# Who rounds the feed-forward weights in a gated cross-attention kernel: VectorE or GpSimd

## The diff under test

The three VectorE passes over each piece in the last 16 periods go. GpSimd does them instead, as the last thing in its period, with a one-column copy of the scale ahead of them and the last pass split in a subtraction and a copy to bfloat16. GpSimd also waits once for the scales at the middle. The magnitude sums of the first half stay where they were.

```diff
--- before.py
+++ after.py
@@ -104,7 +104,7 @@
         w_part = sb("w_part", [128, WP])
         w_sums = sb("w_sums", [128, B])
         w_sum = sb("w_sum", [128, 2])
-        w_cols = sb("w_cols", [128, B])
+        w_cols, w_now = sb("w_cols", [128, B]), sb("w_now", [128, 1])
         head_col, head_one = sb("head_col", [128, 2]), sb("head_one", [128, 2])
         gates_in = sb("gates_in", [128, 2])
         live_b = sb("live_b", [B, NBLK], I32)
@@ -487,6 +487,23 @@
                     pool.sem_inc(met_pool, 1)
                     ffn_round(pool, h, f_out)
 
+                def weights(b):
+                    at_ = (b - B // 2) * WP
+                    column = slice(b, b + 1) if isinstance(b, int) else bass.ds(b, 1)
+                    piece = slice(at_, at_ + WP) if isinstance(b, int) else bass.ds(at_, WP)
+                    pool.tensor_copy(w_now[:], w_cols[:, column]).then_inc(own_w, 1)
+                    pool.wait_ge(own_w, 1)
+                    pool.wait_ge(a_w, 16 * (b + 1) + ONE)
+                    pool.sem_inc(met_pool, 1)
+                    pool.tensor_scalar(w_part[:], w_part[:], w_now[:], ROUND, ALU.mult, ALU.add).then_inc(own_w, 1)
+                    pool.wait_ge(own_w, 2)
+                    pool.tensor_scalar(w_part[:], w_part[:], ROUND - 1.0, ROUND + 1.0, ALU.max, ALU.min).then_inc(own_w, 1)
+                    pool.wait_ge(own_w, 3)
+                    pool.tensor_scalar(w_part[:], w_part[:], -ROUND, 1.0, ALU.add, ALU.mult).then_inc(own_w, 1)
+                    pool.wait_ge(own_w, 4)
+                    pool.tensor_copy(w_q[:, piece], w_part[:]).then_inc(a_wuse, 1)
+                    pool.sem_clear(own_w)
+
                 def period(b, j, t, late):
                     ffn = not isinstance(b, int) or b >= 1
                     if ffn:
@@ -501,8 +518,13 @@
                     if ffn:
                         for h in range(2):
                             rounded(b - 1, h)
-
-                batches(pool, period, lambda: None, 1)
+                    if late:
+                        weights(b)
+
+                def middle():
+                    pool.wait_ge(a_wmean, 4 + ONE)
+
+                batches(pool, period, middle, 1)
 
                 def slow(b, n):
                     split_y(B + n, 0)
@@ -784,21 +806,10 @@
                     dve.wait_ge(f_xc, 2 * q + h + 1)
                     ffn_peak(dve, h, f_max)
 
-                def weights(b, late):
+                def weights(b):
                     dve.wait_ge(a_w, 16 * (b + 1) + ONE)
-                    if not late:
-                        dve.tensor_reduce(w_sums[:, bass.ds(b, 1)], w_part[:], AX.X, ALU.add,
-                                          apply_absolute_value=True).then_inc(a_wuse, 1)
-                        return
-                    at_ = (b - B // 2) * WP
-                    scale = w_cols[:, b:b + 1] if isinstance(b, int) else w_cols[:, bass.ds(b, 1)]
-                    out_ = w_q[:, at_:at_ + WP] if isinstance(b, int) else w_q[:, bass.ds(at_, WP)]
-                    dve.tensor_scalar(w_part[:], w_part[:], scale, ROUND, ALU.mult, ALU.add).then_inc(own_w, 1)
-                    dve.wait_ge(own_w, 1)
-                    dve.tensor_scalar(w_part[:], w_part[:], ROUND - 1.0, ROUND + 1.0, ALU.max, ALU.min).then_inc(own_w, 1)
-                    dve.wait_ge(own_w, 2)
-                    dve.tensor_scalar(out_, w_part[:], ROUND, 1.0, ALU.subtract, ALU.mult).then_inc(a_wuse, 1)
-                    dve.sem_clear(own_w)
+                    dve.tensor_reduce(w_sums[:, bass.ds(b, 1)], w_part[:], AX.X, ALU.add,
+                                      apply_absolute_value=True).then_inc(a_wuse, 1)
 
                 moments(last, 0, 32 + ONE)
                 dve.wait_ge(a_mask, 32)
@@ -845,7 +856,8 @@
                     heads_out(last, b, 1)
                     if more_pairs(t, 1):
                         moments(last, t + 1, 32 * (t + 2) + ONE)
-                    weights(b, late)
+                    if not late:
+                        weights(b)
                     k_half(m, 0, 1, 1)
                     v_chunk(m, 0, 1, 3)
                     if more_pairs(t, 1):
```

## The computation

```python
# attention, 16 heads of 32, pad_mask over the query rows
q = (x @ Wq.T).reshape(B, N, H, d).transpose(0, 2, 1, 3)
kv = (y @ Wkv.T).reshape(B, N2, 2, H, d).transpose(2, 0, 3, 1, 4)
attn = jnp.einsum('bhnd,bhmd->bhnm', q * scale, k)
attn = jnp.where(pad_mask[:, None, :, None], attn, jnp.float32(-1000000000.0))
attn = jax.nn.softmax(attn, axis=-1)
out = jnp.einsum('bhnm,bhmd->bhnd', attn, v)
# feed-forward
def weight_quant(w):
    scale = 1.0 / jnp.clip(jnp.mean(jnp.abs(w)), 1e-05)
    q = jnp.clip(jnp.round(w * scale), -1.0, 1.0) / scale
    return w + jax.lax.stop_gradient(q - w)
def bitlinear(x, w, b):
    xq = act_quant(rmsnorm(x))
    wq = weight_quant(w)
    return jnp.einsum('bsd,fd->bsf', xq, wq) + b
# the whole
x = x + jnp.tanh(g_xattn[0]) * attention(layernorm(x), ctx_768, mask, Wq, Wkv)
x = x + jnp.tanh(g_ffn[0]) * feed_forward(layernorm(x), w1, b1, w2, b2)
```

## Where the time went without the edit

| what | value |
|---|---|
| median of 3 runs | 2009.47 us (2008.81 to 2011.82) |
| profiled execution, its time | 2010.51 us |
| profiled execution, its span | 2008.7 us |
| TensorE busy | 1901.0 us (95%) |
| VectorE busy | 1291.0 us (64%) |
| ScalarE busy | 1000.9 us (50%) |
| GpSimd busy | 689.5 us (34%) |
| mean granted TensorE clock | 0.982 |

### Profiler output for the unedited kernel

One profiled execution on the slowest core, in us unless ns is written; L12 is line 12 of the kernel. 1 busy time (PEld: TensorE's weight loads), 2 busy tenths in 40 slices (PEclk: granted clock), 3 DMA queues, 4 the chain that ended last, 5 costly groups with the idle time before them and its releaser, 6 DMA issues. The chain is left out here.

```text
span 2008.7 us, 40361 instructions
## 1 busy us (share of the span) xinstructions
PE 1901.0 (95%) x13922; PEld 1474.0 (73%) x13923; DVE 1291.0 (64%) x2199; ACT 1000.9 (50%) x1639; POOL 689.5 (34%) x1011
## 2 busy tenths in 40 slices
PE   6999999999999999999999999999984999999998
PEld 6888888888888887787878787878772555555554
DVE  3556565565656655666656565666564888888885
ACT  3444444444444443433334343334333888888886
POOL 1134453333435434343434343434331422222222
PEclk9999999999999999999999999999997999999999
DMA  4122222223322222222222232322114222222221
GB/s 146 49 79 73 68 79 73 73 81 95 91 68 72 68 86 69 74 68 72 68 72 78 62 98 55 104 64 81 45 46 126 80 80 79 78 83 82 83 79 43
DMA packets 83693, 154.17 MB, mean 77 GB/s; under 512 B 9726, under 2 KB 24062, under 8 KB 83510
## 3 DMA queue, kind: packets, MB, share of 16 engines
q1 hardware_dynamic: 83310, 153.24, 25.3%
q10 hardware_dynamic: 328, 0.25, 0.0%
HBM read 112.99 MB, written 40.81 MB: 77 GB/s over the span
## 5 line engine op out<-in xcount | busy, mean ns | idle before, releaser
L568 ACT ACTIVATE prob<-psum,nmax 114x750 f32<-114x750 f32 x256 | 225.3, 884 | 275.1 <-DVE nmax L742 275.1
L747 DVE TENSOR_TENSOR k_l<-psum,k_h 128x376 fp32r<-128x376 f32 (+1 forms) x256 | 139.5, 545 | 275.2 <-ACT k_h L559 275.2
L261 POOL TENSOR_TENSOR f_x<-f_c,f_x 112x512 f32<-112x512 f32 x64 | 76.1, 1190 | 688.8 <-DMA f_c<-vmean_rows 665.3
L559 ACT ACTIVATE k_h<-psum 128x376 fp32r<-128x376 f32 (+1 forms) x256 | 123.9, 484 | 337.3 <-PE psum L1025 335.8
L1025 PE MATMUL psum<-y_h,wkv_h 128*128 128x376 f32 (+1 forms) x768 | 276.6, 360 | 1.0 <-DVE q_l L735 1.0
L1035 PE MATMUL psum<-wkv_h,y_h 128*125 128x512 f32 x576 | 242.6, 421 | 32.0 <-DVE k_l L747 31.3
L742 DVE TENSOR_REDUCE nmax<-psum 114x1 f32<-114x750 f32 x256 | 228.4, 934 | 67.3 <-PE psum L1014 62.8
L1025 PE MATMUL psum<-y_l,wkv_h 128*128 128x376 f32 (+1 forms) x768 | 255.9, 333 | 0.0
L1025 PE MATMUL psum<-y_h,wkv_l 128*128 128x376 f32 (+1 forms) x768 | 255.7, 333 | 0.0
L1035 PE MATMUL psum<-wkv_l,y_h 128*125 128x512 f32 x576 | 232.7, 404 | 0.0
L1035 PE MATMUL psum<-wkv_h,y_l 128*125 128x512 f32 x576 | 232.0, 403 | 0.0
(11 more groups left out here) (120 smaller groups left out, 3323.9 us busy)
## 6 DMA issues: line engine op xcount, KB each, us to landing
y<-in_ctx_t SPq DMA_DIRECT2D x32, 1125.0 KB, 5.9
w_part<-in_w_t SPq DMA_DIRECT2D x32, 512.0 KB, 7.0
x_rows<-f_x SPq DMA_DIRECT2D x64, 224.4 KB, 2.8
x<-x_rows SPq DMA_DIRECT2D x56, 256.5 KB, 2.8
f_x<-in_x SPq DMA_DIRECT2D x64, 224.0 KB, 5.5
out_rows<-yo SPq DMA_DIRECT2D x56, 256.0 KB, 2.0
xq_rows<-f_q SPq DMA_DIRECT2D x64, 112.0 KB, 2.6
xq<-xq_rows SPq DMA_DIRECT2D x56, 128.0 KB, 2.2
```

The costliest lines, as they stand in the source:

```text
L568: act.activation(prob[:, e, :], ps_score[e][0:RP], ACT.Exp, bias=nmax[:, i:i + 1], accum_out=den[:, i:i + 1]).then_inc(p.exp, 1)
L747: dve.tensor_tensor(k_l[:, g, s0:s1], ps_proj[k_bank[par][g, hf]][:, 0:s1 - s0], k_h[:, g, s0:s1].bitcast(F32), ALU.subtract).then_inc(a_k ...
```

## Forecast, written ahead of the run

TensorE was taken to set the time through the attention. From 2009.5 us, 16 periods times 3.3 us (53 us) gained, less 2 us at the end, gave 1958 us, range 1944 to 1976.

## Timing with the edit

New time over old: 0.9734, so faster.

| | before | after |
|---|---|---|
| median | 2010.39 us (4 runs) | 1957.38 us (4 runs, 1954.94 to 1957.76) |
| ratio of after to before | | 0.9734, 95% interval 0.9717 to 0.9751 |
| span of the profiled execution | 2008.7 us | 1955.4 us |
| VectorE busy | 1291.0 us | 1225.1 us |
| GpSimd busy | 689.5 us | 793.6 us |

A forecast was written before the change was run, and what follows sets the result against it.

The forecast's parts named there:

- the second half of the attention would run at the pace of the first: Second half of the attention, some 8% slower before: without VectorE's three weight passes it runs at the first half's pace.
- What holds the weight pass: Odd periods, VectorE's first weight pass: its 5.74 us read as held up by GpSimd's three y_l subtractions (4.45 us).
- The size a period: Second half of the attention: 3.3 us gained in each of 16 periods, 53 us in sum.
- That cost at the end: End of the last period, before the feed-forward phase: 0 to 3 us allowed for GpSimd's passes, 2 us taken off.
- GpSimd's new work: End of GpSimd's period: three passes over 1024 columns and a copy, estimated 5.5 us, off the path.
- The other side: GpSimd's new passes hold up VectorE's probability copies and query parts, 4 us a period: about 2025 us; slower 0.03.

## Looking back

### Why the prediction was right, and where it was off

The main cause of the gain is a collision between two engines, not the amount of work that left VectorE. The attention runs in periods, one for each sequence, in pairs of an even and an odd one. In an odd period of the second half the first of VectorE's three weight passes took 5.74 us instead of 0.75 us, since GpSimd was making passes of its own: an addition to the feed-forward rows and three subtractions for y_l, the low parts of a later context. The key and value evictions stood behind it, and TensorE waited 4.21 us and then ran slowly. With the weight passes left on VectorE and only GpSimd's three y_l subtractions moved behind its rounding, the kernel took 1947.6 us, faster than the 1957.38 us of the change. With one such pass put back in its old place on VectorE, after the change, it took 1996.91 us; with two reductions of 1.21 us each put there instead, three times the undisturbed work, 1976.41 us. And where y_l had been moved already, the change brought only 4.7 us more (1942.86 us). The amount of work isn't free in this kernel, as the 19.0 us of the two reductions show: they push back a chain that a second collision has lengthened. How the 53 us divide between the two isn't shown; the single pass put back costs 39.5 of them.

The Trainium skill, page "SBUF — State Buffer", section "Who interferes with whom", states that a VectorE `tensor_scalar` in its two-port mode and a GpSimd instruction can't have the shared pair of ports together, that the later one is fully blocked, and that `tensor_reduce` on trn2 never contends. The traces agree: scale passes of 0.75 and 0.74 us grew to 5.74 and 5.84 us, and 32 reductions beside the same GpSimd work stayed within 1207 to 1220 ns. The page lets the blocked one wait for the whole instruction of the other; here it waited for four instructions in a row, and the measurement decides.

Point by point:

- That the second half of the attention would run at the pace of the first: it does. In 185.6 us of either half TensorE is now busy 183.77 us at a granted clock of 1.00; before, the second half had 173.19 us at 0.97.
- What holds the weight pass. The prediction read it as the y_l subtractions, which begin 0.75 us after the pass. That is part of it. The pass starts while GpSimd is still adding the bias row (before: that addition from 1219.67 us for 1.09 us, the pass from 1219.98 us), is held from its start, and doesn't get in between the four GpSimd instructions that follow one another. With y_l moved, the addition alone held it for 1.34 us in all.
- The size a period. The prediction took 3.3 us, times 16, for 53 us. That product has two errors that offset each other in part. Where GpSimd forms y_l, in 14 of the 16 periods, the gain was 7.6 us a pair, 3.8 us a period, 53 us in all. In the last pair it forms none, the first weight pass took 1.07 and 1.54 us there, and that pair gave 2.4 us and not 6.6 us. So 55.5 us were gained in the attention. Of the 7.6 us about 5.3 us are waits (4.21 + 0.26 + 1.72 us before, 0.92 us now). The rest is the clock. After the 4.21 us wait the mean granted clock was 0.56 over 3 us, close to the lower level of 1.2 GHz, and nine matmuls of 512 columns took mostly 0.63 us instead of 0.39 us:

```profile
1228.00:1231.00 3.00, 3.00 (x9) 2.29 (x10) 2.39 (x5) 0.00 (x0) 0.86 (x2) 0.56 0.00 0
```

- That cost at the end. The prediction took off 2 us for GpSimd's passes at the end of the last period. There was none to see: TensorE waited 14.72 us for its first feed-forward rows against 14.79 us before, and GpSimd was through 9.4 us ahead of that. The profiled feed-forward phase was 2.2 us longer with the same instructions, which is why 55.5 us at its start are 53.3 us at the end. The weight work on GpSimd isn't the reason, as the phase took 479.5 us with y_l moved alone and 477.5 us with one pass put back. The granted clock was lower over its last 60 us (0.94 against 0.98); why stays open. So the 2 us of the sum were met by something else, and that the total came out at 1958 us against 1957.38 us measured is in part luck.
- GpSimd's new work. The prediction estimated 5.5 us a period from a pass over 512 columns of 693 ns; it is 7.1 us, as the clamp takes 3.66 us where the other two took 1.12 and 1.05 us. The term was mis-sized and cost nothing: with the clamp done twice, 10.8 us a period, the kernel took 1958.31 us.
- The other side. That GpSimd's passes would in turn hold VectorE at the end of its period, for 2025 us, didn't come about. VectorE's copies of the probabilities and the query parts stand beside those passes, and none was held: no copy of 256 took over 516 ns and no query part of 64 over 455 ns, against 516 and 456 ns before. Both take an input from PSUM; whether that is why they weren't held isn't shown.

Left in the kernel after is the same collision in the even period: the normalising pass over xa, the rows of the next pair, takes 1.99 us beside y_l and 0.55 us without it, and TensorE waits 0.92 us. That is where the 10 us come from by which it is slower than the kernel with y_l moved alone: its pairs take 89.3 us in both halves of the attention, there they take 88.26 and 88.81 us, and its last pair gives 2.4 us back. With both changes made the kernel is 14.5 us faster than with the studied one.

### What to carry to other kernels

When one instruction is many times longer than its twins of the same shape, look at what the other engine does in that very stretch before you weigh the work: here 0.75 us of VectorE work cost several us a time because of where it stood. Moving either side of the collision cured it here; reordering the engine with slack (GpSimd's y_l behind its rounding) was both cheaper and worth more than carrying the work across. To tell a collision from plain volume, put back a pass of the form that collides, and beside it more work of a form that doesn't.

### What the runs showed of the hardware

- GpSimd's pass with max and min over 128 x 1024 float32 took 3.66 us, the ones with multiply and add 1.12 us and with add and multiply 1.05 us, the copy to bfloat16 1.04 us. VectorE did the same clamp in 0.69 us.
- The blocking goes both ways. In an even period of before, GpSimd's one-column steps for the normalisation took 0.72 and 1.49 us beside VectorE's weight passes, and 0.19 and 0.55 us beside the two reductions put in their place. The first two rows are the kernel before, the others the one with the reductions:

```profile
1176.30 0.72 POOL L462 TENSOR_SCALAR x_var<-x_mv 114x1 f32<-114x1 f32 x1 [0.32 <-DVE x_mv L720]
1177.10 1.49 POOL L464 TENSOR_TENSOR x_rstd<-x_var,half 114x1 f32<-114x1 f32 x1
1064.08 0.19 POOL L464 TENSOR_SCALAR x_var<-x_mv 114x1 f32<-114x1 f32 x1 [0.32 <-DVE x_mv L744]
1064.35 0.55 POOL L466 TENSOR_TENSOR x_rstd<-x_var,half 114x1 f32<-114x1 f32 x1
```

- A VectorE product of two one-column tiles in SBUF took 0.15 us alone and 0.69 us beside y_l (0.99 us in the kernel with the two reductions). The Trainium skill, page "SBUF — State Buffer", section "Who interferes with whom", has VectorE instructions with two SBUF inputs contend with GpSimd's reads as well; these numbers agree.
- Whether a held pass gets in between two GpSimd instructions differed: in odd periods it waited for four in a row, in even ones the pass over xa was through after 1.98 us while three y_l passes spread over 5.8 us. No run here shows what decides that.
